# The query projection of an attention kernel reads a second copy of the normalised input, laid out in its own column order

**Profile.** How to read it: one execution, slowest core, us unless ns; L and a number is a source line. 1 busy time by engine, 2 the same in 40 slices (tenths; PEclk the granted TensorE clock), 3 DMA queues, 4 the chain that set the end, 5 groups by cost and what they waited for, 6 DMA issues and landing times.

```text
span 1610.5 us, 41367 instructions
## 1 busy us (share of the span) xinstructions
PE 1548.9 (96%) x16040; PEld 975.1 (61%) x16040; DVE 1340.3 (83%) x3593; ACT 1240.3 (77%) x1351; POOL 741.1 (46%) x743
## 2 busy tenths in 40 slices
PE   4999999999999999999999999999999999999997
PEld 1366666666666666666666666666666666666664
DVE  3278988989888897988989898897988888888895
ACT  1667877878777787878878787787878878787873
POOL 4853635445353553625455363544636355342300
PEclk9999999999999999999999999999999999999998
DMA  1899999999999999999999999999999999999992
GB/s 61 298 331 339 341 380 344 358 354 367 365 332 371 351 364 354 352 360 352 373 346 364 369 340 369 350 366 348 354 377 341 371 343 352 356 364 368 345 415 87
DMA packets 80435, 550.40 MB, mean 342 GB/s; under 512 B 9328, under 2 KB 10096, under 8 KB 14704
## 3 DMA queue, kind: packets, MB, share of 16 engines
q1 hardware_dynamic: 43376, 279.31, 47.3%
q10 hardware_dynamic: 36864, 268.45, 45.4%
HBM read 274.57 MB, written 273.15 MB: 340 GB/s over the span
## 4 chain that ended last, share of the span: by engine, by line
PE 83%; DVE 8%; ACT 3%; issue 2%; DMA 2%; POOL 1%; POOLq 0%; ACTq 0%; DVEq 0%
PE ps_pt L603 29%; PE ps_av L617 14%; PE ps_job L560 12%; PE ps_pos L584 11%; PE ps_job L521 7%; PE ps_job L524 4%; DVE sc_sb L494 3%; DVE sc_sb L499 3%; ACT pt_sb L402 3%; PE ps_con L594 1%; PE ps_job L539 1%; PE ps_job L530 1%; DVE stats L427 1%; PE ps_job L547 1%; PE ps_job L535 1%
## 5 line engine op out<-in xcount | busy, mean ns | idle before, releaser
L494 DVE CUSTOM_DVE_ANT_0 sc_sb<-ps_con,sc_sb 128x512 f32<-128x512 f32 x1024 | 663.3, 685 | 200.6 <-PE ps_con L594 199.5
L392 ACT COPY pos_sb<-ps_pos 128x1024 f32<-128x1024 f32 x510 | 519.6, 1019 | 164.8 <-PE ps_pos L584 160.9
L499 DVE TENSOR_SCALAR sc_sb<-sc_sb,nmax 128x512 f32<-128x512 f32 x1024 | 594.8, 621 | 0.1
L603 PE MATMUL ps_pt<-c_sb,sc_sb 128*128 128x128 f32 x4096 | 561.2, 280 | 14.0 <-ACT pt_sb L402 8.4
L402 ACT ACTIVATE pt_sb<-ps_pt 128x1024 f32<-128x1024 f32 x512 | 524.9, 1025 | 46.6 <-PE ps_pt L603 44.8
L603 PEld LDWEIGHTS ps_pt<-c_sb,sc_sb 128*128 128x128 f32 x4096 | 441.7, 142 | 142.8 <-issue 85.9
L617 PEld LDWEIGHTS ps_av<-pt_sb,v_sb 128*9 128x9 f32 x8192 | 173.1, 90 | 254.3 <-issue 146.7
L617 PE MATMUL ps_av<-pt_sb,v_sb 128*9 128x128 f32 x8192 | 320.9, 274 | 1.5 <-ACT pt_sb L402 0.6
L594 PE MATMUL ps_con<-k_stack,q_stack 26*128 26x512 f32 x1024 | 278.1, 497 | 14.0 <-DVE nmax L494 11.6
L584 PE MATMUL ps_pos<-p_stack,q_stack 26*128 26x512 f32 x1024 | 270.4, 504 | 0.8 <-POOLq L319 0.5
L316 POOL TENSOR_TENSOR q_stack<-act_sb,c_sb 128x512 fp32r<-128x512 f32 x64 | 66.9, 1046 | 292.6 <-ACT act_sb L365 292.2
(11 more groups left out here) (69 smaller groups left out, 1014.3 us busy)
## 6 DMA issues: line engine op xcount, KB each, us to landing
shift<-pos_sb SPq DMA_DIRECT2D x256, 1026.0 KB, 8.1
sc_sb<-shift ACTq DMA_DIRECT2D x256, 1024.0 KB, 9.0
x_sb<-in_x SPq DMA_DIRECT2D x16, 256.0 KB, 6.8
out<-x_sb SPq DMA_DIRECT2D x16, 256.0 KB, 10.5
stack_w_sb<-in_stack_w SPq DMA_DIRECT2D x1, 512.0 KB, 4.6
c_sb<-in_consts SPq DMA_DIRECT2D x1, 422.0 KB, 4.3
o_t<-in_wp SPq DMA_DIRECT2D x1, 256.0 KB, 5.2
heads<-in_pe_t SPq DMA_DIRECT2D x1, 256.0 KB, 5.7
```

The lines of the kernel that those rows point to most:

```text
L392: act.copy(to, ps_pos[:, :, :]).then_inc(s_pe, 1)
L494: dve.tensor_tensor_reduce(sc_sb[:, m % N_SC, t, :], ps_con[:, k, :], sc_sb[:, m % N_SC, t, :], -SCALE, 3.4e38, ALU.add, ALU.min, nmax[:, ...
L499: dve.tensor_scalar(sc_sb[:, m % N_SC, t, :], sc_sb[:, m % N_SC, t, :], nmax[:, m % N_SC, t:t + 1], None, ALU.subtract).then_inc(s_sub, 1)
L603: last = pe.transpose(ps_pt[:, j % 2, t * P:(t + 1) * P], sc_sb[:, u % N_SC, t, j * P:(j + 1) * P], id_sb)
```

**Starting point.**

| | before |
|---|---|
| median of 3 runs | 1613.72 us (1611.61 to 1614.08) |
| the profiled execution | 1612.27 us, span 1610.5 us |
| PE (TensorE matmul) busy | 1548.9 us, 96% |
| DVE (VectorE) busy | 1340.3 us, 83% |
| ACT (ScalarE) busy | 1240.3 us, 77% |
| POOL (GpSimd) busy | 741.1 us, 46% |
| chain of waits | PE 83%, DVE 8%, ACT 3%, issue 2%, DMA 2% |
| granted TensorE clock | 0.993 of full speed |
| data moved by DMA | 550.40 MB, mean 342 GB/s |

**Task.**

```python
xn = _layernorm(x)
# attention branch (it normalises xn once more, with gain and bias)
q = (xn2 @ Wq + bq).reshape(B, S, H, dh)        # likewise k and v
p = (pe @ Wp).reshape(S, H, dh)
content = jnp.einsum('bihd,bjhd->bhij', q + u_bias, k)
pos = _relative_shift(jnp.einsum('bihd,jhd->bhij', q + v_bias, p))
attn = jax.nn.softmax((content + pos) * scale, axis=-1)
head = jnp.einsum('bhij,bjhd->bihd', attn, v).reshape(B, S, Dm) @ Wo + bo
# MLP branch: three layers with weights of +1 and -1, relu between them
return x + head + ffn
```

**Change tried.** The job TZ writes the transposed, scaled and biased input twice: once as it stands in PSUM, to a new tile `z_q`, and once reordered to `z_t`, as before. The query projection reads `z_q` in order, where it read `z_t` through a view with a stride of four columns.

```diff
         z_t = sb("z_t", [P, S])
+        z_q = sb("z_q", [P, S])
...
                 elif name == "TZ":
+                    act.activation(z_q[:, :], ps_job[:, :], ACT.Identity, bias=BB, scale=G)
                     last = act.activation(z_t[:, :].rearrange("d (a q t) -> d t q a", a=4, t=NT),
                                           ps_job[:, :].rearrange("d (t q a) -> d t q a", a=4, t=NT),
                                           ACT.Identity, bias=BB, scale=G)
...
                 if name == "QG":
-                    return [lambda: pe.matmul(ps_job[:, :], wq[:, c * P:(c + 1) * P],
-                                              z_t[:, :].rearrange("d (a q t) -> d t q a", a=4, t=NT), start=True, stop=True)]
+                    return [lambda: pe.matmul(ps_job[:, :], wq[:, c * P:(c + 1) * P], z_q[:, :],
+                                              start=True, stop=True)]
                 if name == "KG":
                     return [lambda: pe.matmul(ps_job[:, :], wk[:, c * P:(c + 1) * P], z_t[:, :],
                                               start=True, stop=True)]
```

**Effect.** New time over old: 0.9678, so faster.

The changed kernel takes 1561.88 us (median of 4 runs, 1560.89 to 1562.38), against 1613.9 us for the kernel before, measured beside it. The ratio is 0.9678, with a 95% interval from 0.9661 to 0.9695: 52 us less. The span of the profiled execution fell from 1610.5 to 1560.0 us.

The account below looks back on a forecast made before the run. The prediction took TensorE to bound the kernel where the change acts: 1613.7 us less 61 for query jobs, plus 5 for ScalarE passes and 9 for VectorE waits, gave 1567 us, 1553 to 1590 us 8 times in 10.

Parts of the forecast that it names:

- TensorE sets the pace where the change acts: Around the query projections, TensorE was taken as the limit: busy 96% of the span, 83% of the chain of waits.
- a query job will become a key job: Each of 64 query projections on the chain falls from 1.82 us to the key job's 0.86, 61 us in all.
- The reason for the difference between query and key matmuls: Query matmuls average 1085 ns against 638 for key matmuls because they read the normalised input in strides of four columns.
- The added ScalarE passes cost 5 us: 16 added passes over the transposed input, 11 us of ScalarE mostly off the chain, add 5 us to the time.
- the held projection buffer: At the transposed input's copy, the added pass holds the projection buffer longer; 0.3 us allowed for it.
- the delay of the copy of positions: On ScalarE, the added pass delays the next copy of positions; 0.3 us allowed for it.
- VectorE keeps back 9 us, as the query jobs are where it catches up: Two subtractions end last ahead of a query job; shortened jobs return part as VectorE waits, 15% or 9 us.
- The DMA queues leave room for 3% more rate: The two large DMA queues fill 47.3% and 45.4% of 16 engines' span; 3% more rate should fit, leaving little.
- The sum: Whole kernel: 1613.7 - 61 + 5 + 9 = 1567 us.

Follow-up runs that it names:

- the copy alone: Changed kernel with the second copy written, but the query projection reading the reordered tile through the old view: 1621.99 us against 1611.93 for the kernel before.
- the reading alone: Changed kernel without the second copy; the query projection reads the reordered tile in order, giving another query order: 1554.04 us against 1611.93 for the kernel before.

**Why the prediction was right.**

**TensorE sets the pace where the change acts, and a query job will become a key job: right.** The main cause of the measured outcome is the reading pattern of the query matmuls. Read in order, they take 629 ns in place of 1085, a job on the chain 0.86 us in place of 1.82, and with this part of the change alone the kernel took 1554.0 us against 1611.9: 57.9 us less. The forecast said 61 us before deductions (64 times 0.96).

**The reason for the difference between query and key matmuls was put down to a stride of four columns: right in kind, loose in words.** The view was not one stride of four columns but single elements 512 bytes apart, in runs of four. A plain step of 16 bytes was as slow (1076 ns); pairs of neighbours, 512 bytes apart and with as many levels in the pattern, took 642 ns. What counts is a neighbour, not the distance of the jump (642 ns beside 629 in order).

**The added ScalarE passes cost 5 us: the way was right, the size too small.** With the copy alone the kernel was slower by 10 us (ratio 1.0063, from 1.0044 to 1.0082), and in the changed kernel it accounts for 5.5 to 7.8 us (1561.9 against 1554.0 us without the copy). The forecast gave 0.3 us a batch; the distance between two batches was 0.42 to 0.45 us longer with the pass than without it. It named two ways, the held projection buffer and the delay of the copy of positions. With the pass moved behind the release of the buffer the kernel still cost 0.62% over the one before, so the hold adds nothing. ScalarE's lateness does, and in the timeline it reaches TensorE by way of the exponential: the copy of positions came 0.67 us later too, but the next position matmuls started no later for it. The batches make some 7 of the 10 us; the rest fits the falls of TensorE's clock, told below.

**VectorE keeps back 9 us, as the query jobs are where it catches up: this step failed.** It had a true observation, that subtractions end last ahead of a query job, and drew the wrong conclusion. The stall ahead of the job is the same 0.81 us after the change. The reading alone brought 57.9 us of 61, so this term can hold 3 us at most. And with VectorE relieved by 120 us in both kernels (the subtraction covering half of the columns), the gain was 47 us, not more than the 52 us without relief. VectorE fell from 17% idle to 13%: shorter query jobs took away idle time that it did not need. Its share of the chain did rise, from 8% to 19%, but it did so with the copy alone as well (18%), where no query job was shortened, and only to 12% with the new reading alone. So most of the rise goes with the added pass and not with the shorter query jobs.

**The DMA queues leave room for 3% more rate: right.** They moved 353 GB/s where they moved 342, and 354.8 (550.4 MB in the 1551.1 us span) with the reading alone.

**The sum.** 61 us less 5 for ScalarE and 9 for VectorE gave 47, a time of 1567 us; it was 52 us and 1561.9 us. The measured terms are 57.9 less 5.5 to 7.8. An underrated ScalarE term and an overrated VectorE term went opposite ways, the second by more. That 1567 us came within 5 us of the time is in part luck; what the forecast had right on its merits is the 61 us, nearly all of the effect.

**What to carry to other kernels.**

Look at matmuls of the same shape and different mean time before anything else: here one view, without a wait to its name, cost 57.7 us of a busy TensorE, and the price of putting it right was read from its neighbour in the table. Let the stream of a float32 matmul have at least two neighbouring elements; larger jumps between such pairs cost almost nothing here (642 ns beside 629). Where engines run in a tight ring, a pass of 0.77 us on an engine with 20% idle still cost 0.4 us each time: one may place it where the next operations of that engine have slack, or produce the second layout on another engine (neither was tried here).

**What the runs showed of the hardware.**

The price of the old reading is not there at the start of the kernel. The timeline of the kernel before, at its first query job and at one in the middle, and then that of the changed kernel at its first:

```profile
17.62 2.17 PE L521 MATMUL ps_job<-z_t,stack_w_sb 128*128 128x512 f32 x2 [2.71 <-ACT z_t L360]
...
803.35 1.98 PE L521 MATMUL ps_job<-z_t,stack_w_sb 128*128 128x512 f32 x2
```

```profile
18.38 2.08 PE L523 MATMUL ps_job<-z_q,stack_w_sb 128*128 128x512 f32 x2 [3.38 <-ACT z_t L362]
```

Here two matmuls take 2.17 us with the old view and 2.08 in order; later, in the middle of the kernel, 1.98 and 1.02 us. TensorE's other work at the start takes 1.6 to 2 times its later time as well (four transposes 1.08 us, later 0.60; a position matmul 0.79, later 0.50), so this looks like its lower clock, at which the slow reading would just keep up; but the granted clock in the profile's stretches reads 1.00 there, so that it isn't shown.

The granted clock falls for a moment now and then, each time just after a wait for VectorE. In the changed kernel, busy time by stretch (PE, PEld, DVE, ACT, POOL), then granted clock, DMA share and GB/s:

```profile
440.00:460.00 20.00, 19.12 (x206) 12.13 (x203) 17.88 (x58) 15.72 (x19) 12.46 (x13) 0.91 0.95 347
...
450.00:455.00 5.00, 5.00 (x43) 3.44 (x40) 3.01 (x10) 3.43 (x4) 2.34 (x3) 0.79 1.00 390
```

and the timeline inside it:

```profile
446.58 0.50 PE L596 MATMUL ps_con<-k_stack,q_stack 26*128 26x512 f32 x1 [0.69 <-DVE nmax L496]
...
447.61 1.09 PE L605 MATMUL ps_pt<-c_sb,sc_sb 128*128 128x128 f32 x8
...
450.34 1.94 PE L605 MATMUL ps_pt<-c_sb,sc_sb 128*128 128x128 f32 x8
```

TensorE had been idle for 0.69 us before 446.58, waiting for VectorE. The eight transposes at 447.61 still take 1.09 us, those at 450.34 take 1.94, near twice as long; from 449 to 452 us the granted clock reads 0.50, the lower level of 1.2 GHz. The batch with such a fall is longer than its neighbours by 1.2 to 1.4 us (93.93 us beside 92.61 in the changed kernel).

The wait alone does not bring the fall. It comes once a batch: beyond 130 us into the span and before its last 10 us 13 times, both in the kernel before and in the changed one, and two of them are followed by a fall in each. With the copy alone there are five falls, and with the reading alone none, though its 13 waits are as long (0.68 to 0.69 us). The timeline and a stretch of the kernel before where no fall follows (columns of the stretch as above):

```profile
652.25 0.50 PE L594 MATMUL ps_con<-k_stack,q_stack 26*128 26x512 f32 x1 [0.69 <-DVE nmax L494]
```

```profile
640.00:660.00 20.00, 18.98 (x211) 12.09 (x200) 17.16 (x49) 15.02 (x18) 11.96 (x13) 1.00 0.95 360
```

In the kernels with VectorE relieved this wait is shorter. The waits of the changed kernel and of the relieved changed kernel: us in total, times, longest.

```profile
PE ps_con L596 <- DVE nmax L496: 11.8, 15, 2.7
```

```profile
PE ps_con L596 <- DVE nmax L496: 8.3, 15, 2.6
```

Without the longest, that is 0.65 us each beside 0.41, and in the same part of the span neither relieved kernel has a fall. So the falls go with the longer wait, though the relief shortened VectorE's other work too. What decides which of the equal waits is followed by a fall stays open. In the profiled execution of the kernel with the copy alone, 7 us come from the batches (0.44 us in each of sixteen), and 3 to 4 us from three more falls than in the kernel before.

VectorE's subtraction has no fixed time. Timeline of the changed kernel, VectorE's subtractions and GpSimd:

```profile
739.57 0.88 DVE L501 TENSOR_SCALAR sc_sb<-sc_sb,nmax 128x512 f32<-128x512 f32 x2
740.96 0.61 POOL L326 CAST h<-act_sb 128x512 fp32r<-128x512 f32 x1 [4.05 <-ACT act_sb L370]
741.59 1.91 DVE L501 TENSOR_SCALAR sc_sb<-sc_sb,nmax 128x512 f32<-128x512 f32 x2
741.66 1.55 POOL L327 TENSOR_TENSOR h<-act_sb,h 128x512 fp32r<-128x512 f32 x1
```

This pair took 0.88 us while GpSimd was idle and the next 1.91 us with GpSimd at work beside it, and GpSimd's operation took 1.55 us there, where its mean is 1.30. The slow pair ended 0.29 us after GpSimd's operation did. The Trainium skill (SBUF — State Buffer, SBUF: two separate sides) says that the two engines share one pair of ports and that, for some of VectorE's operations, one engine fully blocks while the other holds it. By that rule, the trace agrees; that the one stood still for the whole of the other's operation is not shown.
